# Rows stage: the third tile of each four goes from VectorE to ScalarE and GpSimd

## The edit

Tile 2 of each four is treated as tile 3 was. ScalarE scales both from `p_yg`'s second bank into `scaled` (two tiles of the buffer `un` now), with no wait for VectorE any more (the semaphore `row_first` goes); GpSimd adds both in one instruction of 128x512 and norms both in two instructions; VectorE adds tiles 0 and 1, takes their stats, and takes the stats of tiles 2 and 3 after GpSimd's add. ScalarE norms two tiles, no longer three.

```diff
-        scaled = [un[0][:, 0, :], un[1][:, 0, :]]
+        scaled = [un[0][:], un[1][:]]
...
-                    row = rows[:, (j + 1) * WIDE + WIDE - 1, :]
+                    row = rows[:, (j + 1) * WIDE + 2:(j + 2) * WIDE, :]
                     pool.wait_ge(scaled_ready, j + 2)
                     pool.tensor_tensor(row, row, scaled[(j + 1) % 2], ALU.add).then_inc(row_last, 1)
                 if j >= 0:
-                    last = WIDE - 1
                     pool.wait_ge(wshift_ready, j + 1)
                     reach(pool, wT_psum, j - 1)
-                    pool.tensor_scalar(wun[j % 2][:, last, 0:E - 1], rows[:, j * WIDE + last, 0:E - 1],
-                                       wrstd[j % 2][:, last:WIDE], wshift[j % 2][:, last:WIDE], ALU.mult, ALU.add)\
-                        .then_inc(wun_last, 1)
+                    for t in (WIDE - 2, WIDE - 1):
+                        ins = pool.tensor_scalar(wun[j % 2][:, t, 0:E - 1], rows[:, j * WIDE + t, 0:E - 1],
+                                                 wrstd[j % 2][:, t:t + 1], wshift[j % 2][:, t:t + 1], ALU.mult, ALU.add)
+                    ins.then_inc(wun_last, 1)
...
                     act.wait_ge(rn_ready, j + 2)
-                    act.wait_ge(row_first, j + 2)
+                    act.wait_ge(yg_psum, j + 2)
                     reach(act, row_last, j)
-                    act.activation(scaled[(j + 1) % 2], p_yg[1][:, chunk(1, E)], ACT.Copy,
-                                   scale=rn[(j + 1) % 2][:, WIDE - 1:WIDE]).then_inc(scaled_ready, 1)
+                    for t in (2, 3):
+                        ins = act.activation(scaled[(j + 1) % 2][:, t - 2, :], p_yg[1][:, chunk(t - 2, E)], ACT.Copy,
+                                             scale=rn[(j + 1) % 2][:, t:t + 1])
+                    ins.then_inc(scaled_ready, 1)
...
-                    for t in range(WIDE - 1):
+                    for t in range(WIDE - 2):
                         ins = act.activation(wun[j % 2][:, t, 0:E - 1], rows[:, j * WIDE + t, 0:E - 1], ACT.Identity,
...
-                    for t, done in ((2, row_first), (0, None), (1, h1_ready)):
+                    for t in range(2):
                         row = rows[:, j * WIDE + t, :]
-                        ins = dve.scalar_tensor_tensor(row, p_yg[t // 2][:, chunk(t % 2, E)], rn[j % 2][:, t:t + 1], row,
+                        ins = dve.scalar_tensor_tensor(row, p_yg[0][:, chunk(t, E)], rn[j % 2][:, t:t + 1], row,
                                                        ALU.mult, ALU.add)
-                        if done is not None:
-                            ins.then_inc(done, 1)
+                    ins.then_inc(h1_ready, 1)
                 if split:
                     xlo(j - 3, (0,))
                 if j < N:
                     dve.wait_ge(h1_ready, j + 1)
-                    for t in range(WIDE - 1):
+                    for t in range(2):
                         dve.bn_stats(stats[:, t, :], rows[:, j * WIDE + t, :]).then_inc(wstat_a, 1)
                 if split:
                     xlo(j - 3, (1, 2, 3))
                 if j < N:
                     dve.wait_ge(row_last, j + 1)
-                    dve.bn_stats(stats[:, WIDE - 1, :], rows[:, j * WIDE + WIDE - 1, :]).then_inc(wstat_a, 1)
+                    for t in range(2, WIDE):
+                        dve.bn_stats(stats[:, t, :], rows[:, j * WIDE + t, :]).then_inc(wstat_a, 1)
```

More of the change, by code:

```diff
@@ L285, in token_phase @@
         h1_ready = sem("h1_ready")
-        row_first = sem("row_first")
         scaled_ready = sem("scaled_ready")
```

## The computation

```python
h = tokenizer(x); h = concatenate([h, txt], axis=1)
# attention: every row of out @ w_out + b_out is divided by its norm, times g_out * sqrt(256), and added
h = h + attn(layernorm(h))
# LSTM over the 4608 rows, on the normed rows
y = layernorm(h)                      # (h - mean) / sqrt(var + 1e-5), over the 256 features
lstm_out = lstm(y, W_ih, W_hh, b_ih, b_hh)
return h + (2 * lstm_out + prefix * fw + suffix * bw)
```

## The kernel as it stood

| | before |
|---|---|
| time, median of 3 (lowest to highest) | 624.77 us (624.71 to 626.33) |
| profiled execution: its time / span of the slowest core | 625.46 us / 623.5 us |
| spans of the 8 cores | 620.4 to 623.5 us |
| rows stage, from `cw` (L1107) to the first instruction of the scan | 183.3 to 240.2 us |
| granted TensorE clock in every 10 us of it | 1.00 |
| 205 to 230 us: busy of DVE / ACT / POOL / PE | 23.75 / 23.83 / 18.60 / 21.84 us of 25.00 |
| start of `wrstd` (GpSimd, L531), fours 0 to 8 | 193.89, 199.03, 202.83, 208.66, 213.84, 218.51, 224.01, 228.67, 231.98 us |
| mean of one, 128x256: DVE scale-and-add L1132 / DVE stats L1141 | 477 / 413 ns |
| mean of one on GpSimd: add 128x256 (L539) / another add of two 128x512 (L468) | 733 / 1157 ns |

### Profiler output for the unedited kernel

One profiled execution on the slowest core, in us unless ns is written; L12 is line 12 of the kernel. 1 busy time (PEld: TensorE's weight loads), 2 busy tenths in 40 slices (PEclk: granted clock), 3 DMA queues, 4 the chain that ended last, 5 costly groups with the idle time before them and its releaser, 6 DMA issues.

```text
span 623.5 us, 25869 instructions; the slowest of 8 cores (620.4 to 623.5 us)
## 1 busy us (share of the span) xinstructions
PE 575.0 (92%) x10281; PEld 541.3 (87%) x10281; DVE 473.9 (76%) x1705; ACT 418.9 (67%) x1475; POOL 321.0 (51%) x671
## 2 busy tenths in 40 slices
PE   1997999999988978999999999999999999999953
PEld 1876888888876768999999999999999999999953
DVE  3768888888866897777777777777777778777784
ACT  6675888876736995545455454677777777777773
POOL 4586787776776771222222222355455455545552
PEclk9999999999999998999999999999999999999987
DMA  8610111010000000000000000000000000000006
GB/s 180 197 48 18 36 35 26 27 35 3 2 1 0 3 1 3 4 2 4 4 4 2 3 4 4 4 4 3 5 3 4 4 4 4 4 4 4 4 2 154
DMA packets 12411, 13.24 MB, mean 21 GB/s; under 512 B 1656, under 2 KB 11262, under 8 KB 12032
## 3 DMA queue, kind: packets, MB, share of 16 engines
q1 hardware_dynamic: 12288, 11.56, 7.3%
HBM read 9.20 MB, written 2.36 MB: 19 GB/s over the span
## 4 chain that ended last, share of the span: by engine, by line
PE 25%; issue 20%; POOL 12%; DVE 1%; POOLq 1%; ACT 0%
PE g L1488 13%; PE g L62 12%; POOL hid L1260 4%; POOL run L1351 4%; POOL sums L1332 4%; POOLq L77 1%; POOL part L1327 1%; DVE inc L1687 1%; PE g L1542 0%; ACT sums L1434 0%; DVE cpair L1597 0%; DVE picked L1616 0%; DVE below L1696 0%; DVE cpair L1592 0%; PE g L1475 0%
## 5 line engine op out<-in xcount | busy, mean ns | idle before, releaser
L1488 PE MATMUL g<-hop,whh 128*128 128x64 f16 x6000 | 199.4, 193 | 1.9 <-DVE hop L1602 1.8
L62 PE MATMUL g<-xr_words,wih 128*128 128x192 f16 (+3 forms) x2112 | 191.6, 244 | 1.0 <-PEq L106 1.0
L1488 PEld LDWEIGHTS g<-hop,whh 128*128 128x128 f16 x6000 | 188.8, 98 | 3.6 <-DVE hop L1602 2.5
L62 PEld LDWEIGHTS g<-xr_words,wih 128*128 128x128 f16 x2112 | 166.4, 98 | 1.2 <-issue 1.1
L1379 ACT ACTIVATE gi<-g 128x128 f32<-128x128 f32 x252 | 56.4, 275 | 97.4 <-PE g L1488 95.4
L1260 POOL TENSOR_TENSOR hid<-fo,tc 128x64 f32<-128x64 f32 x144 | 49.4, 364 | 104.3 <-ACT tc L1387 104.3
L1592 DVE SCALAR_TENSOR_TENSOR cpair<-gi 128x64 f32<-128x64 f32 x252 | 49.9, 227 | 69.9 <-ACT gi L1379 69.9
L1260 POOL TENSOR_TENSOR warm_h<-fo,tc 128x64 f32<-128x64 f32 x108 | 36.6, 357 | 113.5 <-ACT tc L1387 113.5
L1597 DVE TENSOR_TENSOR_SCAN cpair<-fo,cpair 128x128 f32<-128x128 f32 x252 | 93.3, 412 | 0.0
L1387 ACT ACTIVATE tc<-cpair 128x64 f32<-128x64 f32 x252 | 65.7, 261 | 31.0 <-DVE cpair L1597 24.1
L1382 ACT ACTIVATE fo<-g 128x128 f32<-128x128 f32 x252 | 73.7, 293 | 1.6
(11 more groups left out here) (184 smaller groups left out, 892.3 us busy)
## 6 DMA issues: line engine op xcount, KB each, us to landing
xc<-x SPq DMA_DIRECT2D x16, 256.0 KB, 2.8
out<-inc SPq DMA_DIRECT2D x9, 256.0 KB, 4.2
xr_words<-w_ih SPq DMA_DIRECT2D x1, 1024.0 KB
xr_words<-w_hh SPq DMA_DIRECT2D x1, 1024.0 KB, 8.1
wun_both<-w_spline SPq DMA_DIRECT2D x3, 256.0 KB, 5.9
rows<-txt SPq DMA_DIRECT2D x2, 256.0 KB, 8.1
ekT_both<-w_ih SPq DMA_DIRECT2D x1, 512.0 KB
squares<-w_qkv SPq DMA_DIRECT2D x1, 384.0 KB, 7.9
```

What stands on the lines that cost most here:

```text
L62: return pe.matmul(out[:, g, :, cols], wih[:, wp, kc, m, :], xr[:, xp, kc, l0:l0 + GROUP, k0 + cols.start:k0 + cols.stop], start=(opens an ...
L1488: last = pe.matmul(gates(s, half, m // 2)[:, m % 2, k, :], whh[:, part[0], kc, half * 4 + m, :], hop[:, par, part[1], kc, :], start=False, ...
```

## Timing with the edit

New time over old: 1.0066, so slower.

| | before | after |
|---|---|---|
| time, median of 6 (lowest to highest) | 624.74 us (623.85 to 626.33) | 629.17 us (628.32 to 641.39) |
| ratio after / before, 95% interval | | 1.0066 (1.0052 to 1.0080) |
| profiled execution, span of the slowest core | 623.5 us (core 2) | 627.0 us (core 7) |

The change costs 4.4 us (3.2 to 5.0 by the interval), three times the 1.4 to 1.6 us that the prediction summed up, and outside its range. (The highest execution after, 641.39 us, is a disturbed one and outside the ratio.)

A forecast was written before the change was run, and what follows sets the result against it. VectorE and ScalarE were taken as both full in the rows stage, with GpSimd becoming a third limit. About +1.1, -0.5 and +0.85 us, together +1.4 to +1.6 us, gave 626.4 us, range 625.1 to 628.0.

The forecast's parts named there:

- passes to the end unchanged: Rows stage to the end: the change acts in the rows stage alone, and its gain or loss there reaches the end unchanged.
- Head of the stage: Four 0 of the rows stage: second scale (0.4), wider add (0.45) and one more stats (0.35) put `wrstd` about 1.1 us later.
- Seven steps from the `wrstd` of four 0 to that of four 7: Middle of the rows stage: at 4.9 us each on GpSimd they take 34.3 us against 34.8, 0.5 less.
- Tail: End of the rows stage: wider add and second stats put `wvar` of the last four 0.85 us later.
- The other side: Seven steps: if GpSimd's step stays under 4.7 us and ScalarE matches it, 2 us more saved, time 624.2 us; no chance given.

## Afterwards

### Why the prediction was wrong

It forecast 626.4 us (625.1 to 628.0) and the kernel took 629.17, a loss of 4.4 us instead of about 1.6. The costs of the moved instructions at the first and the last four were read rightly, the steps between were read 0.6 us too cheap, and what failed by most, 2.2 us, is that the rest was taken to be untouched.

- **What the change gains or loses in the rows stage "passes to the end unchanged": this step failed.** The scan, whose code is the same, took 1.3 to 1.4 us longer. The change takes nine instructions from VectorE's program ahead of the scan, and then VectorE stalled five times for 0.3 to 0.4 us between two instructions of the scan's recurrence, once with a GpSimd instruction beside it, where the step took 3.63 us instead of 2.8. With nine one-column fills at the head of VectorE's program, and nothing else changed, the scan's 125 steps took 356.5 us instead of 357.8 and the kernel 627.5 instead of 629.2. GpSimd's nine additional instructions stayed in and did no harm. With VectorE's records numbered in order, its sequencer's included, every such stall lies a multiple of 128 records from the next, on all cores of all runs: 512 and 384 apart before, 128 to 384 apart after. The Trainium skill, "Runtime: NRT & Kernel Launch", section "Instruction fetch mechanics", says that an engine's instructions come in blocks of 256 and that crossing a block's boundary is mostly hidden. Stalls at fixed places of the program, which move when instructions are taken out ahead of them, go with such boundaries; but the distances of 128 and 384 are no multiples of 256, and five waits of 0.31 to 0.38 us were not hidden, so in both the measurement decides. That the stalls are such boundaries is argued, not shown; that the place of the code makes them is shown.

- **Head of the stage (first `rn` to first `wrstd`), +1.1 us forecast: right**, +1.17 us. The second scale (two take 0.86 us against 0.49), the wider add (1.27 against 0.73) and the second stats behind it (0.75 against 0.43) sum to 1.23; the prediction's own terms, 0.4 + 0.45 + 0.35, add to 1.2.

- **Seven steps from the `wrstd` of four 0 to that of four 7, -0.5 us forecast: mis-sized**, +0.14 us. GpSimd did become the limit, with five steps of 4.91 us as reckoned (4.9); but two took 5.20 us, with 0.25 us in which GpSimd idles until ScalarE, coming late from the high part of an earlier four, has written its scales. Both engines are nearly full (23.69 and 23.52 of 25 us busy from 205 to 230 us), and here the pair ran 0.08 us a step slower than GpSimd's own 4.91 us.

- **Tail, +0.85 us forecast: nearly right**, +0.77 us from the `wrstd` of four 7 to the last `wvar`.

- **The other side** (GpSimd's step under 4.7 us, 624.2 us) did not come about: none of the seven steps was under 4.9 us. With the norm alone moved, where GpSimd keeps 0.3 to 0.5 us of slack, the seven steps did fall by 0.65 us and the kernel took 624.3 us, ratio 0.9986 (0.9974 to 0.9999).

The main cause of the measured 4.4 us is thus in two halves. Moving the third tile's scale and add puts 1.17 + 0.77 us on the chain through `rn`, scale, add, stats and `wvar` at the first and the last four, where no other work hides it: with scale and add alone moved both are there in full though GpSimd has slack, and with the norm alone moved neither is. The other half, 0.70 + 0.19 us of half clock and 1.3 us of VectorE's stalls, comes from code that was not touched. With the nine fills and the unneeded matmuls together the trace is 2.1 us above that of before; the timed difference of that kernel was 0.8 us (-0.1 to 1.9), and why it is smaller than the trace's stays open.

### What to carry to other kernels

When work moves between engines, price the chain at the first and last tile of a stage apart from the steady steps: there a wider instruction costs its full extra time, whatever the engines' shares. A gap of TensorE that grows from 2.4 to 3.7 us may cost more than the gap, as what comes behind it can run at half clock; read the granted clock over a stretch as short as the work in question, and on several cores. And where a long recurrence follows, a change in the number of instructions ahead of it can shift stalls onto its critical instructions: compare the untouched stage step by step before explaining a difference of 0.2%, and try a few empty instructions.

### What the runs showed of the hardware that had not been expected

- Nine instructions fewer on VectorE moved its "issue" stalls in code that comes later: five of 0.31 to 0.38 us on one pair of instructions, against one of 0.16 us. Putting nine back at the very start of the program undid it, on all eight cores (125 steps in 356.3 to 356.6 us). In every trace the places of these stalls lie multiples of 128 VectorE records apart.
- After a gap of 2.44 us of TensorE the first eight turnings ran at full clock on all eight cores of one kernel and at half or partly so on four of another; after 3.65 us two cores of sixteen still ran them at full clock.
- A VectorE instruction that reads a float32 and a float16 tensor (`hop`, 64 columns) took 0.70 us instead of 0.21 to 0.30 when it started 0.05 us after a 0.67 us add of GpSimd, and ended 0.08 us after that. It did so once on each of the eight cores; in the scan before the two didn't meet. That the add held it up is argued from this one meeting.
- A written matmul of float32 128x128 on 64 columns shows as two records, 0.23 us together (16 in 3.74 us) at full clock.
